# The attention values stored without their column of ones, and spread into a padded tile by GpSimd

### What does this kernel compute?

```python
qkv = x @ Wqkv_w.T + Wqkv_b                       # x is a layer norm here
q, k, v = ...                                     # 16 heads of 16 channels each
ctx = _causal_attn(q, k, v)                       # softmax(q k / 4, causal) v, heads apart
conv_out = conv1d(ctx_c, conv_w, padding 1) + conv_b
q2 = conv_out.transpose(0, 2, 1).reshape(b, s, NUM_HEADS, HEAD_DIM)
ctx2 = _causal_attn(q2, k, v)                     # the same k and v
out = ctx2.reshape(b, s, d) @ out_w.T + out_b
```

### What does the change do?

The v tile of `project_qkv`, its copy in DRAM and its loads hold 16 columns for each head in place of 32, so half the bytes. Each load lands in a compact tile (`v_rows`, a ring of 4). GpSimd then copies it into one of two padded tiles, which it has filled with ones at the start of each `attention`; TensorE waits for that copy in place of the load. The two fills with ones at the start of `project_qkv` go.

```diff
-        self.v_ones = nc.dram_tensor("v_ones", [B, P, TT, H * 32], F32, kind="Internal").ap()
+        self.v = nc.dram_tensor("v_rows", [B, P, TT, D], F32, kind="Internal").ap()
...
-        v = [sb(f"v{p}", [P, TT, H, 32]) for p in range(2)]
+        v = [sb(f"v{p}", [P, TT, D]) for p in range(2)]
...
-        CONSTS = 8
+        CONSTS = 6
...
-                    sp.dma_start(sh.v_ones[b], v[p][:, :, :, :].rearrange("p k h c -> p k (h c)")).then_inc(s_vst[p], 16)
+                    sp.dma_start(sh.v[b], v[p][:, :, :]).then_inc(s_vst[p], 16)
...
-                for m in range(2):
-                    pool.memset(v[m][:, :, :, HD:32], 1.0).then_inc(s_const, 1)
-                pool.wait_ge(s_const, 7)
+                pool.wait_ge(s_const, CONSTS - 1)
...
-                            ins = dve.tensor_tensor(
-                                v[p][:, 2 * i + j, :, 0:HD],
-                                vbank[i][:, j * D:(j + 1) * D].rearrange("p (h d) -> p h d", d=HD),
-                                bias_v[:, :].rearrange("p (h d) -> p h d", d=HD), ALU.add)
+                            ins = dve.tensor_tensor(v[p][:, 2 * i + j, :], vbank[i][:, j * D:(j + 1) * D],
+                                                    bias_v[:, :], ALU.add)
...
-        v = [sb(f"v{i}", [P, TT, GH * 32]) for i in ring]
+        v_rows = [sb(f"v_rows{i}", [P, TT, GR]) for i in ring]
+        v = [sb(f"v{i}", [P, TT, GH, 32]) for i in two]
...
-                    sp.dma_start(v[r][:, :, :], v_ones[b, :, :, GH * 32 * r:GH * 32 * (r + 1)]).then_inc(s_v[r], 16)
+                    sp.dma_start(v_rows[r][:, :, :], sh.v[b, :, :, GR * r:GR * (r + 1)]).then_inc(s_v[r], 16)
...
+                def spread_v(i, r, turn):
+
+                    if not is_early(i):
+                        pool.wait_ge(s_pv, i)
+                    wait_apart(pool, s_v[r], 16 * (turn + 1))
+                    pool.tensor_copy(v[r % 2][:, :, :, 0:HD], v_rows[r][:, :, :].rearrange(
+                        "p k (h c) -> p k h c", h=GH)).then_inc(s_v_spread, 1)
+
                 def step(i, r, turn):
                     if there(i, 1):
                         gather_shift(i + 1, r + 1)
+                    spread_v(i, r, turn)
...
+                for j in two:
+                    pool.memset(v[j][:, :, :, :], 1.0).then_inc(s_v_ones, 1)
+                pool.wait_ge(s_v_ones, 2)
                 gather_shift(0, 0)
...
-                        pe.wait_ge(s_v[r], 16 * (turn + 1))
+                        pe.wait_ge(s_v_spread, i + 1)
...
-                        mm = pe.matmul(pv_bank[32 * h:32 * (h + 1), kt * P:S], v[r][:, kt, 32 * h:32 * (h + 1)],
+                        mm = pe.matmul(pv_bank[32 * h:32 * (h + 1), kt * P:S], v[r % 2][:, kt, h, :],
```

More of the change, by code:

```diff
@@ L308, in _ @@
                 pool.memset(sh.minus_half[:, :], -0.5).then_inc(s_const, 1)
-                for m in range(2):
-                    pool.memset(v[m][:, :, :, HD:32], 1.0).then_inc(s_const, 1)
-                pool.wait_ge(s_const, 7)
+                pool.wait_ge(s_const, CONSTS - 1)
                 pool.affine_select(out=sh.ident[:, :], in_=sh.ident[:, :], compare_op=ALU.not_equal, fill=1.0, base=0,
                                    pattern=[[-1, P]], channel_multiplier=1).then_inc(s_const, 1)
-                pool.wait_ge(s_const, 8)
+                pool.wait_ge(s_const, CONSTS)
                 ln.deviation(pool, 0)
@@ L320, in _ @@
                         half = sh.pick[:, j, j * TILE:(j + 1) * TILE]
-                        pool.wait_ge(s_const, 8 + j * TILES + i)
+                        pool.wait_ge(s_const, CONSTS + j * TILES + i)
                         pool.affine_select(out=half, in_=half, compare_op=ALU.not_equal, fill=1.0, base=-i * TILE,
@@ L327, in _ @@
                         rows = mask[i * TILE:(i + 1) * TILE, :]
-                        pool.wait_ge(s_const, 8 + TILES * TILES + TILES * n + i)
+                        pool.wait_ge(s_const, CONSTS + TILES * TILES + TILES * n + i)
                         pool.affine_select(out=rows, in_=rows, compare_op=ALU.is_ge, fill=NEG, base=base,
                                            pattern=[[-sign, P]], channel_multiplier=sign).then_inc(s_const, 1)
-                pool.wait_ge(s_const, 8 + TILES * TILES + TILES * TILES)
+                pool.wait_ge(s_const, CONSTS + TILES * TILES + TILES * TILES)
                 for k in heads.k:
@@ L688, in take_lo, with attention @@
                               ALU.subtract).then_inc(self.s_lo, 1)
-def attention(nc, sh, name, heads, v_ones, after):
+def attention(nc, sh, name, heads, after):
     with ExitStack() as ctx:
@@ L705, in attention @@
         raw = [sb(f"raw{i}", [P, S]) for i in two]
-        v = [sb(f"v{i}", [P, TT, GH * 32]) for i in ring]
+        v_rows = [sb(f"v_rows{i}", [P, TT, GR]) for i in ring]
+        v = [sb(f"v{i}", [P, TT, GH, 32]) for i in two]
         max_bank, exp_bank, pv_bank = sh.psum[0:3], sh.psum[3:3 + EXP_BANKS], sh.psum[7]
-        s_v = [sem(f"v{i}") for i in ring]
+        s_v, s_v_ones, s_v_spread = [sem(f"v{i}") for i in ring], sem("v_ones"), sem("v_spread")
         s_fill = sem("fill")
@@ L1818, in hybrid_layer @@
             project_qkv(nc, sh, x, w_qkv, b_qk, b_v, heads, conv_w, out_w, rounded)
-            attention(nc, sh, "attn1", heads, sh.v_ones, context)
+            attention(nc, sh, "attn1", heads, context)
             heads = HeadLoads(sh, "attn2", loads, sh.q2_parts, sh.k_parts)
@@ L1822, in hybrid_layer @@
             context = Context(sh, "proj_in", buffers, 0, sh.out_w[:, :, :], out_b)
-            attention(nc, sh, "attn2", heads, sh.v_ones, context)
+            attention(nc, sh, "attn2", heads, context)
         sh.after_attention(ctx)
```

### Where does the old version spend its time?

How to read it: one execution, slowest core, us unless ns; L and a number is a source line. 1 busy time by engine, 2 the same in 40 slices (tenths; PEclk the granted TensorE clock), 3 DMA queues, 4 the chain that set the end, 5 groups by cost and what they waited for, 6 DMA issues and landing times. The chain is left out here.

```text
span 1458.9 us, 32120 instructions
## 1 busy us (share of the span) xinstructions
PE 1356.0 (93%) x10628; PEld 1015.9 (70%) x10628; DVE 972.3 (67%) x1924; ACT 726.3 (50%) x1243; POOL 251.7 (17%) x497
## 2 busy tenths in 40 slices
PE   5978999999899999999987799999898999899998
PEld 4865666656477655566657688888787788778886
DVE  5766888888622788888859767666655555565555
ACT  2322777777622377777752255454442442344444
POOL 4100112122110122232324302101221221000000
PEclk8995999999999599999998799999999999999999
DMA  8996667877475467877742000000000000000000
GB/s 269 372 389 183 150 176 192 198 197 193 118 233 207 108 160 181 200 193 189 190 119 96 22 13 0 1 0 1 1 1 0 1 1 0 1 16 29 14 29 29
DMA packets 103723, 163.14 MB, mean 112 GB/s; under 512 B 11424, under 2 KB 54048, under 8 KB 102368
## 3 DMA queue, kind: packets, MB, share of 16 engines
q1 hardware_dynamic: 102752, 161.29, 39.0%
q0 software_dynamic: 896, 0.92, 0.3%
HBM read 94.01 MB, written 67.63 MB: 111 GB/s over the span
## 5 line engine op out<-in xcount | busy, mean ns | idle before, releaser
L870 DVE TENSOR_REDUCE block_max<-bank 128x4 f32<-128x512 f32 x640 | 407.8, 683 | 94.7 <-PE bank L927 93.8
L844 ACT ACTIVATE attn_probs<-bank 128x512 f32<-128x512 f32 x640 | 347.7, 598 | 189.0 <-PE bank L927 187.3
L1301 PE MATMUL bank<-xt_sb,expert_parts_sb 128*128 128x512 f32 (+1 forms) x1536 | 366.6, 398 | 3.9 <-POOL tail_ones L1433 2.3
L1301 PEld LDWEIGHTS bank<-xt_sb,expert_parts_sb 128*128 128x128 f32 x1536 | 287.6, 189 | 72.1 <-POOL tail_ones L1433 2.4
L934 PE MATMUL bank<-k,q 48*128 48x512 f32 (+3 forms) x1024 | 313.4, 403 | 23.1 <-PEq L277 12.6
L947 PE MATMUL bank<-q,k 49*128 49x512 f32 (+3 forms) x1024 | 300.7, 371 | 2.6 <-DMA q<-q_parts 1.8
L1311 ACT ACTIVATE spare<-bank,ffn_bias 128x512 f32<-128x512 f32 x256 | 175.6, 688 | 217.7 <-PE bank L1301 190.4
L1320 DVE SCALAR_TENSOR_TENSOR spare<-spare,ffn_share 128x512 f32<-128x512 f32 x224 | 167.0, 756 | 116.7 <-ACT spare L1311 116.2
L947 PEld LDWEIGHTS bank<-q,k 49*128 49x128 f32 x1024 | 164.7, 192 | 100.4 <-ACT attn_probs L844 88.1
L927 PE MATMUL bank<-later,pick 64*128 64x128 bf16 (+2 forms) x1280 | 203.8, 244 | 0.0
L934 PEld LDWEIGHTS bank<-k,q 48*128 48x128 f32 x1024 | 171.0, 198 | 43.4 <-DVE block_max L870 23.9
(11 more groups left out here) (135 smaller groups left out, 1451.8 us busy)
## 6 DMA issues: line engine op xcount, KB each, us to landing
k<-k_parts SPq DMA_DIRECT2D x128, 192.0 KB, 3.6
q<-q_parts SPq DMA_DIRECT2D x128, 192.0 KB, 3.7
attn_v<-v_ones SPq DMA_DIRECT2D x64, 256.0 KB, 3.9
weighed<-attn_raw SPq DMA_DIRECT2D x64, 256.0 KB, 2.0
q_parts<-qkv_out_parts SPq DMA_DIRECT2D x16, 512.0 KB, 5.8
k_parts<-qkv_out_parts SPq DMA_DIRECT2D x16, 512.0 KB, 5.0
v_ones<-qkv_v SPq DMA_DIRECT2D x8, 1024.0 KB, 7.5
spare<-weighed SPq DMA_DIRECT2D x32, 256.0 KB, 4.1
```

The lines of the kernel that those rows point to most:

```text
L844: act.activation(probs[r % 2][:, u, :], exp_bank[exp_bank_of(r, u)][:, :], ACT.Exp, scale=SCALE).then_inc(s_exp_read, 1)
L870: dve.tensor_reduce(out, blocks, AX.X, ALU.max).then_inc(s_max_read, 1)
L1301: mm = pe.matmul(self.unit_bank[u % 4][:, :], self.sh.expert_parts[wi][:, k, e, m * P:(m + 1) * P], self.sh.xt[:, xi, k, bass.ds(S * b, S) ...
```

### How fast was the old version?

| what | value |
|---|---|
| time, median of 3 | 1459.39 us (1458.61 to 1461.93) |
| profiled execution, own time | 1460.4 us |
| its span | 1458.9 us |
| granted TensorE clock, mean | 0.951 |
| busy in the span: PE, DVE, ACT, POOL | 93%, 67%, 50%, 17% |
| `project_qkv`, until the first matmul of the first `attention` | 0 to 115 us |
| PE busy, 200 to 300 us (first `attention`) | 98.43 of 100 us, DMA share 0.78 |
| v stores of `project_qkv` | 8 of 1024 KB |
| v loads of both `attention`s | 64 of 256 KB, median 3.9 us to landing |
| all DMA traffic | 163.14 MB |

### What happened to the run time?

New time over old: 0.9951, so close to no change.

The changed kernel takes 1456.34 us (median of 20 runs, 1451.51 to 1461.1), the kernel before 1462.01 us (20 runs, 1458.61 to 1468.9) measured beside it. The ratio is 0.9951, 95% interval 0.9938 to 0.9965: 0.49% faster, about 7.2 us of 1462 (5.1 to 9.1 by the interval). It is not the quotient of the two medians, which is 0.9961, a difference of 5.67 us; that lies in the interval too. The profiled execution took 1456.77 us, its span is 1455.2 us.

A forecast was written before the change was run, and what follows sets the result against it. The prediction took transfers to bound the projection from 60 us to its end, with SyncE's backlog delaying the attention. Smaller stores of v save 8 to 10 us, all else about nothing: 1459.4 - 9 = 1450.4, named 1450 us, 1442 to 1456.5.

The forecast's parts named there:

- the stores of v are on the path, and the block ends with the last of them: End of the projection: SyncE's backlog delays the attention to 115.0 us; the store of v at 113.31 is its last transfer.
- The size, 8 to 10 us for 4.2 MB at 400 GB/s, all on the path: Projection: 0.52 MB less in each of 8 stores of v gives 10 us, counted as 8 to 10.
- one or two stores: Early projection: the first one or two stores of v fall where the DMA is not full, lowering 10 us to 8 to 10.
- The idle stretch of TensorE: Between projection and attention: TensorE's 12.60 us of idleness was expected to become a gap of 3 to 5 us.
- an end a few us earlier: End of the projection: TensorE's own work, the floor, would end a few us before 102.4 us.
- the clock would still fall: Behind the idle stretch: a gap of 3 to 5 us probably still lowers the clock, so nothing is counted for it.
- At most 13 us to be had: End of the projection: with TensorE's own work as floor and the last store some 3 us behind, no more than about 13 us.
- The halved loads gain nothing and the copy costs nothing: Attention: TensorE is busy nearly throughout; GpSimd's copy, 0.3 to 0.6 us, 64 times, fits its waits and costs about nothing.
- the forecast's strongest way to a slower end: Attention: copies hold up VectorE's reductions, 0.3 us for each of 64 groups, giving about 1470 us; slower had chance 0.07.
- The time: Whole kernel: 1450 us, 1442 to 1456.5; faster 0.84, within 0.2% 0.09, slower 0.07.
- the sum of 1450.4: Whole kernel: 1459.4 us before the change minus 9 us for the smaller stores of v.

### Why was the prediction right in its mechanism, and where it was off?

The main cause: the projection ends when SyncE has issued its backlog of stores, the DMA engines are nearly full until then, and the change takes 4.2 MB from these stores, 3.4 MB of it between 60 us and the start of the attention. With the store of v alone put back to its old size, the loads halved and the copies kept, the first attention started at 114.87 us again (115.00 before the change, 107.85 after it) and the time was 0.9992 of the kernel before (0.9972 to 1.0012). So the stores carry the gain of about 7 us.

- **That the stores of v are on the path, and the block ends with the last of them:** right, except for the last store itself. It was issued at 113.31 us and then at 106.08 us, the attention started 1.7 and 1.8 us behind it, and its lead of 7.15 us was the same 612 us later. But the block waits only for the issue of that store, not for its bytes: they still move when the attention runs. From the first store of the last batch to the start of the attention it took 9.48 us before and 9.30 us after (105.52 to 115.00, 98.55 to 107.85), so 6.97 us of the lead were won ahead of it.
- **The size, 8 to 10 us for 4.2 MB at 400 GB/s, all on the path:** this term was too large, it measured 7.15 us. From 60 us to the attention the kernel moved 21.8 MB before (55.00 us at 397 GB/s) and 18.4 MB after (47.85 us at 385 GB/s). The 3.4 MB less are 8.6 us at the old rate. Of the other 0.8 MB about 0.2 went before 60 us (18.1 and 17.8 MB were moved until then), where the prediction put one or two stores, and about 0.6 went behind the start of the attention, whose first 10 us moved 2.3 and 1.7 MB; that is about what the last store saves. The 18.4 MB that are left then move at 385 in place of 397 GB/s and take 1.4 us more. So two steps failed: to count the last store in full, and to take the mean rate as the same for what is left. Why the rate fell stays open. It was lower where TensorE had no gap left (387 GB/s from 80 to 94 us, with 14.00 of 14 us busy; 415 and 12.80 before). Slower stores of q and k would be a reason, but the trace speaks against it: with seven of the eight stores of v left out, the last 3.6 us in which only stores of q and k were being issued moved 409 GB/s. The measured 7.15 us is itself uncertain by about 1 us: with the same projection as after the change and four copies of v by GpSimd for each group in place of one, the attention started at 106.64 us in the one execution that was profiled, where the clock had come back earlier in the projection.
- **The idle stretch of TensorE, foretold to shrink to 3 to 5 us:** wrong, it went from 12.60 to 9.90 us. TensorE itself ended earlier by 4.4 us (98.0 for 102.4), since it no longer waited for the backlog (its gaps between 60 us and its end fell from 4.4 to 0.5 us), and so most of the gain went ahead of the gap. A gap of 3 to 5 us fits the forecast start, 9 us earlier at 106, only if TensorE still ends near 102.4; with an end a few us earlier, which the prediction itself named, the gap had to be wider. That the clock would still fall was right: it was at 0.50 from 102.4 us, and it was at 0.50 even behind a gap of 3.91 us, with seven of the eight stores of v left out. So no gain came from the clock, as was counted.
- **At most 13 us to be had:** too low. With seven of the eight stores of v left out the attention started 14.7 us ahead of the kernel before, as TensorE then ended at 96.4 us and no store of v followed it.
- **The halved loads gain nothing and the copy costs nothing:** right. The attentions took 612.7 and 612.6 us from their first product with v to the last. The copy measured 0.397 us where 0.3 to 0.6 was estimated; the two fills with ones took 0.99 us at 107.74 us, and GpSimd still waited 8.27 us behind them for the first turned shifts. With four copies for each group in place of one the ratio to the kernel before was 0.9949 (0.9927 to 0.9971), beside 0.9951 with one. A reduction on VectorE took 682 to 683 ns in all of these kernels, so the forecast's strongest way to a slower end, copies that hold up the reductions, did not come about. The Trainium skill, in "GPSIMD Engine Reference", section "Specifications", says that GpSimd and VectorE share SBUF interfaces and names VectorE's two-port modes and its instructions with two SBUF inputs as those that contend. The trace agrees as far as it goes: the reductions read one PSUM bank, and 76 us more of copies left them at 683 ns.
- **The time:** 1450 us was named, with 1442 to 1456.5; 1456.34 us was measured, 5.9 us above the sum of 1450.4. The kernel before came out at 1462.01 us over 20 runs, 2.6 us above the median of 3 that the sum started from, and the two medians lie 5.67 us apart where 9 were counted. That the time still fell 0.16 us inside the range is luck, beside a scatter of some 10 us among runs.

### What carries over to other kernels?

Where a stage ends with a backlog of stores and the next one waits for its end on every engine, bytes saved ahead of the last issue are time saved, whatever engine is busiest on the average; read it from the DMA share near 1.0 and from the issues that follow the last matmul. The last store counted here only until it was issued, so most of its bytes save nothing. Price the bytes at no more than the measured mean rate, and read the rate beside the share: the rate fell from 415 to 387 GB/s where the engine that makes the data had no gap left, with the share still at 1.03. A copy on an engine that waits a whole step ahead of its user was free here, four times over, and worth its price because it made the transfers of a full stage smaller.

### What was not expected of the hardware?

The granted clock stayed at 0.50, the lower of its two levels (1.2 GHz), long after TensorE was at work again. TensorE was idle for 12.6, 9.9 and 3.9 us at the end of the projection with the stores of v full, halved and all but one left out; each time the clock was at 0.50 when the attention began and for the first 30 us of it (to about 146, 139 and 131 us, from starts at 115.0, 107.9 and 100.3). In the kernel before TensorE was busy for 8.42 of the 10 us from 120 to 130 and for 9.96 of the next 10, all at 0.50. In the profiled execution with four copies of v for each group it took about 50 us (106.6 to 157), and that execution was the longest of its nine, 9.8 us above their median. From 135 to 160 us its clock was 0.57 where it was 0.92 with one copy, which is worth 8.8 us. So executions of the same program can differ by nearly 9 us through the moment at which the clock comes back.

The transfers of the projection ran at 397 GB/s in the mean over 55 us, at 411 over 20 of them, on one core, most of them stores. The Trainium skill, in "DMA: Bandwidth & Descriptors", section "Where 436 GB/s comes from", gives 435 GB/s for the SBUF side and about 358 for the share of one core in the HBM, and says that the latter binds transfers between HBM and SBUF. The trace differs on the second figure, which did not bind here, and these means stay below the first; what a second busy core would change, no run here shows. The loads of v, whose runs went from 512 to 256 bytes, landed in a median of 3.6 us (3.9 before), only 0.3 us sooner with half the bytes. Whether the shorter runs take part of that saving is not shown; the attentions did not get longer by it.
